# Masked attention stages of a graph network block: fused score passes, half tiles at the start, four accumulator banks, sums on GpSimd

### What is the reference?

```python
def _gat(inp, adj_mask, W, a):
    h = jnp.matmul(inp, W)
    f1 = jnp.matmul(h, a[:F_, 0])
    f2 = jnp.matmul(h, a[F_:, 0])
    e = jax.nn.leaky_relu(f1[:, :, None] + f2[:, None, :], 0.2)
    e = jnp.where(adj_mask[None, :, :] > 0, e, NEG_INF)
    att = jax.nn.softmax(e, axis=2)
    return jax.nn.elu(jnp.einsum('bij,bjf->bif', att, h))
...
out = _gat(jax.nn.relu(out), adj, W_hand, a_hand)
out = jax.nn.elu(out) + residual
return jax.nn.relu(out)
```

### What was edited?

- The two passes of a tile are now `max(s2, -s1) - nbias`, then a reducing pass with `s2quarter` that writes the negated score and its row minimum, which is the bias of the exponential. `s2quarter` is `s2row` times 0.25, half made by VectorE, half by ScalarE. The columns `S1` and `STEEP_S1` of H, and the small operations `below` and `shift`, go.
- For tiles 0 and 1 the first half of the first pass runs before the last score columns are there (`vector_early`).
- The reciprocal of tile t-1 stands between the two passes of tile t.
- All three stages use one order: tiles 0 to 2 by halves, the others whole. The filler transposes after tile 0 go.
- Four accumulator banks (4 to 7). The outputs of tile t are read after the exponential of tile t+4; those of tiles 4 to 7 after the last copy. The next stage's first transpose waits for the outputs of tiles 0 to 5.
- Hand stage: H of the first pair is made before the later score parts, which are split at other tiles; GpSimd makes the sums of tiles 1, 3 and 5, and VectorE's closing operations are in a new order.

```diff
+HALVED = 3
+ACC_RING = 4
-HAND_S2 = ((7, 0, 2), (1, 4, 7), (7, 2, 4), (2, 7, 8))
+HAND_S2 = ((7, 0, 2), (1, 2, 4), (7, 4, 7), (2, 7, 8))
...
+    def scalar_quarter(self, act):
+        act.wait_ge(self.s2_made, PAIRS)
+        act.activation(self.m["s2quarter"][:, HALF:N], self.s2row[:, HALF:N], ACT.Copy, scale=0.25).then_inc(self.quarter_made, 1)
+
+    def vector_steep(self, dve, t, cols=slice(0, N)):
+        dve.scalar_tensor_tensor(out=self.m["y"][:, t % 2, cols], in0=self.s2row[:, cols],
+                                 scalar=self.H[:, t, MINUS_S1:MINUS_S1 + 1], in1=self.nbias[:, t, cols],
+                                 op0=ALU.max, op1=ALU.subtract).then_inc(self.steep_made, 1)
+
+    def vector_early(self, dve):
+        half = slice(0, HALF)
+        dve.wait_ge(self.s2_made, PAIRS // 2)
+        dve.wait_ge(self.H_made, 1)
+        dve.wait_ge(self.w["nbias_made"], NT)
+        self.vector_steep(dve, 0, half)
+        dve.tensor_scalar(self.m["s2quarter"][:, half], self.s2row[:, half], 0.25, None,
+                          ALU.mult).then_inc(self.quarter_made, 1)
+        self.vector_steep(dve, 1, half)
+
     def vector_scores(self, dve, t):
-        one = slice(t, t + 1)
+        if t == 0:
+            dve.wait_ge(self.s2_made, PAIRS)
         if t >= 2:
-            dve.wait_ge(self.pr_made, t - 1)
-        dve.scalar_tensor_tensor(out=self.m["t"][:, t % 2, :], in0=self.s2row[:],
...
+            dve.wait_ge(self.t_made, t - 1)
+            dve.wait_ge(self.H_made, t // 2 + 1)
+        self.vector_steep(dve, t, slice(HALF if t < 2 else 0, N))
+        if t == 0:
+            dve.wait_ge(self.quarter_made, 2)
+        if t >= 1:
+            self.vector_rden(dve, t - 1)
+        dve.wait_ge(self.steep_made, t + 3)
+        dve.tensor_tensor_reduce(self.m["t"][:, t % 2, :], self.m["y"][:, t % 2, :], self.m["s2quarter"][:], -STEEP, HIGHEST,
+                                 ALU.add, ALU.min, self.minus_max[:, t:t + 1]).then_inc(self.t_made, 1)
...
+    def gpsimd_sum(self, pool, t):
+        pool.wait_ge(self.exp2_made, t + 1)
+        pool.wait_ge(self.rest_made, t + 1)
+        pool.tensor_tensor(self.m["part"][:, t, :], self.m["part"][:, t, :], self.m["ev"][:, t, :],
+                           ALU.add).then_inc(self.odd_sum_made, 1)
...
     def vector_hand(self, dve):
+        self.vector_early(dve)
         for t in range(NT):
-            self.vector_max(dve, t)
-            self.vector_shift(dve, t)
             self.vector_scores(dve, t)
...
+        self.vector_sum(dve, 0)
+        self.vector_hand_x(dve, 0)
+        self.vector_sum(dve, 2)
+        self.vector_cut(dve, 6)
+        self.vector_hand_x(dve, 1)
+        self.vector_hand_x(dve, 2)
+        self.vector_sum(dve, 4)
+        self.vector_hand_x(dve, 3)
+        self.vector_hand_x(dve, 4)
+        self.vector_cut(dve, 7)
+        self.vector_hand_x(dve, 5)
+        self.vector_sum(dve, 6)
+        self.vector_hand_x(dve, 6)
+        self.vector_sum(dve, 7)
+        self.vector_hand_x(dve, 7)
...
+    def scalar_stage(self, act):
         for t in range(NT):
             self.scalar_exp(act, t)
-            if t >= 1:
+            if 1 <= t <= HALVED:
+                self.scalar_evacuate_half(act, t - 1, 1)
+            elif t > HALVED:
                 self.scalar_evacuate(act, t - 1)
-            if t >= 2:
-                self.scalar_outs(act, t - 2)
+            if t < HALVED:
+                self.scalar_evacuate_half(act, t, 0)
+            if t >= ACC_RING:
+                self.scalar_outs(act, t - ACC_RING)
         self.scalar_evacuate(act, NT - 1)
+
+    def scalar_hand(self, act):
+        self.scalar_stage(act)
+        for t in range(ACC_RING, NT - 2):
+            self.scalar_outs(act, t)
...
+    def scalar(self, act, early):
+        self.scalar_stage(act)
+        for t in range(ACC_RING, NT - 1):
+            self.scalar_outs(act, t)
+        early(NT)
+        self.scalar_outs(act, NT - 1)
+        early(NT + 1)
...
+    def tensor(self, pe, early, late):
         self.tensor_warm(pe)
         for t in range(NT):
-            self.tensor_turned_halves(pe, t)
-            if t >= 1:
+            self.tensor_turned(pe, t)
+            if 1 <= t <= HALVED:
                 self.tensor_weigh_half(pe, t - 1, 1)
-            self.tensor_weigh_half(pe, t, 0)
+            elif t > HALVED:
+                self.tensor_weigh(pe, t - 1)
+            if t < HALVED:
+                self.tensor_weigh_half(pe, t, 0)
         early(NT)
-        self.tensor_weigh_half(pe, NT - 1, 1)
+        self.tensor_weigh(pe, NT - 1)
         late(NT)
...
         hand.scalar_hand_s2(act, 0)
+        hand.scalar_hand_H(act, 0)
         hand.scalar_hand_s2(act, 1)
...
         hand.scalar_hand_s2(act, 3)
-        for p in range(PAIRS):
+        hand.scalar_quarter(act)
+        for p in range(1, PAIRS):
             hand.scalar_hand_H(act, p)
...
-            return turned, lambda t: psum[:, 4 + t % 2, 0:F], prep, len(preps), own, lambda bank: psum[:, bank, :]
+            return turned, lambda t: psum[:, 4 + (t + 2) % ACC_RING, 0:F], prep, len(preps), own, lambda bank: psum[:, bank, :]
...
                 hand.gpsimd_rest(pool, t, fc.o2m1, fc.o2_made, t // HALF_TILES + 1)
+                if t == NT - 3:
+                    hand.gpsimd_sum(pool, 1)
+                if t == NT - 2:
+                    hand.gpsimd_sum(pool, 3)
+                    hand.gpsimd_sum(pool, 5)
...
                     if t == NT:
+                        pe.wait_ge(gat1.out_made, NT - 2)
                         nxt.tensor_turn(pe, 0)
```

More of the change, by code:

```diff
@@ L55 @@
 LOWEST = -3.0e38
+HIGHEST = 3.0e38
 CLIP = 10.0
@@ L58 @@
 SCORE_SCALE = 1.0 / math.sqrt(D)
-S1, MINUS_S1, STEEP_S1 = F, F + 1, F + 2
-FE = F + 3
+MINUS_S1 = F
+FE = F + 1
 def layout(widths):
@@ L197, in __init__ @@
         self.H = c.sb(f"{tag}_H", [P, NT, FE])
-        self.u = c.sb(f"{tag}_masked_max", [P, NT])
-        self.below = c.sb(f"{tag}_below", [P, NT])
-        self.shift = c.sb(f"{tag}_shift", [P, NT])
+        self.minus_max = c.sb(f"{tag}_minus_max", [P, NT])
         self.den = c.sb(f"{tag}_den", [P, NT])
@@ L206, in __init__ @@
         self.H_made = c.sem(f"{tag}_H_made")
-        self.y_max = c.sem(f"{tag}_y_max")
-        self.below_made = c.sem(f"{tag}_below_made")
-        self.shift_made = c.sem(f"{tag}_shift_made")
+        self.quarter_made = c.sem(f"{tag}_quarter_made")
+        self.steep_made = c.sem(f"{tag}_steep_made")
         self.t_made = c.sem(f"{tag}_t_made")
@@ L226, in __init__ @@
             self.sum_made = c.sem(f"{tag}_sum_made")
+            self.odd_sum_made = c.sem(f"{tag}_odd_sum_made")
     def shares(self, p):
@@ L309, in scalar_products @@
         self.scalar_H(act, p)
-    def vector_max(self, dve, t):
+    def scalar_quarter(self, act):
[5 more added lines that the diff above has]
+                                 op0=ALU.max, op1=ALU.subtract).then_inc(self.steep_made, 1)
@@ L314, in vector_max, with vector_scores @@
+    def vector_early(self, dve):
[7 more added lines that the diff above has]
+        self.vector_steep(dve, 1, half)
+    def vector_scores(self, dve, t):
         if t == 0:
             dve.wait_ge(self.s2_made, PAIRS)
-            dve.wait_ge(self.w["nbias_made"], NT)
@@ L360, in vector_finish, with by_gpsimd, vector_sum, vector_hand_x @@
                                      op0=ALU.add, op1=ALU.add).then_inc(self.x_out, 1)
-        else:
[L362 to L368, removed]
+    def by_gpsimd(self, t):
+        return t % 2 == 1 and t < NT - 1
+    def vector_sum(self, dve, t):
+        dve.wait_ge(self.exp2_made, t + 1)
+        dve.wait_ge(self.rest_made, t + 1)
+        dve.tensor_tensor(self.m["part"][:, t, :], self.m["part"][:, t, :], self.m["ev"][:, t, :],
+                          ALU.add).then_inc(self.sum_made, 1)
+    def gpsimd_sum(self, pool, t):
[3 more added lines that the diff above has]
+                           ALU.add).then_inc(self.odd_sum_made, 1)
+    def vector_hand_x(self, dve, t):
+        if self.by_gpsimd(t):
+            dve.wait_ge(self.odd_sum_made, t // 2 + 1)
+        else:
+            dve.wait_ge(self.sum_made, t // 2 + 1 if t < NT - 1 else HALF_TILES + 1)
+        dve.scalar_tensor_tensor(out=self.x[:, t, :], in0=self.m["part"][:, t, :], scalar=0.0, in1=self.x[:, t, :],
+                                 op0=ALU.max, op1=ALU.add).then_inc(self.x_out, 1)
     def vector_cut(self, dve, t):
@@ L374, in vector_hand @@
     def vector_hand(self, dve):
+        self.vector_early(dve)
         for t in range(NT):
-            self.vector_max(dve, t)
-            self.vector_shift(dve, t)
             self.vector_scores(dve, t)
-            if t >= 1:
-                self.vector_rden(dve, t - 1)
         for t in range(NT - 2):
-            if t == NT - 3:
+            if t == HALF_TILES - 1:
                 self.vector_rden(dve, NT - 1)
             self.vector_cut(dve, t)
[L387 to L407, removed]
```

(109 more changed lines are left out.)

19 lines of the change are left out of this document (removed).

### Where does the old version spend its time?

How to read it: one execution, slowest core, us unless ns; L and a number is a source line. 1 busy time by engine, 2 the same in 40 slices (tenths; PEclk the granted TensorE clock), 3 DMA queues, 4 the chain that set the end, 5 groups by cost and what they waited for, 6 DMA issues and landing times.

```text
span 242.1 us, 4750 instructions; the slowest of 8 cores (241.5 to 242.1 us)
## 1 busy us (share of the span) xinstructions
PE 219.4 (91%) x1706; PEld 168.7 (70%) x1706; DVE 190.3 (79%) x492; ACT 163.4 (67%) x297; POOL 26.1 (11%) x58
## 2 busy tenths in 40 slices
PE   6798999989889898789997799999999999889990
PEld 6543432435354596589995599988888888679990
DVE  2599898999999797699995999970696634599955
ACT  2248999678888566569975588965404324779992
POOL 1510026000001023000031000130000000000050
PEclk9999999999999999999999999999999999999999
DMA  5897354100034300000000000000000000000002
GB/s 130 244 320 265 109 173 133 44 3 0 3 106 145 100 3 0 0 3 0 3 3 1 0 3 0 3 1 0 4 0 0 0 3 0 0 1 3 0 3 87
DMA packets 4759, 11.46 MB, mean 47 GB/s; under 512 B 384, under 2 KB 2432, under 8 KB 4608
## 3 DMA queue, kind: packets, MB, share of 16 engines
q1 hardware_dynamic: 4736, 11.16, 15.2%
HBM read 10.63 MB, written 0.52 MB: 46 GB/s over the span
## 4 chain that ended last, share of the span: by engine, by line
PE 47%; DVE 25%; issue 14%; ACT 9%; DMA 2%; POOL 1%; DVEq 0%; ACTq 0%; POOLq 0%; SPq 0%
PE psum L933 11%; DVE gat_y L319 7%; PE psum L614 6%; PE psum L1258 5%; PE psum L1286 3%; PE psum L1281 3%; PE psum L605 3%; PE psum L766 3%; ACT att_wt L1343 3%; DVE att_wt L1456 2%; DVE ln_stats L118 2%; DMA x<-in_x 2%; PE psum L728 2%; DVE gat_t L335 2%; PE psum L1173 1%
## 5 line engine op out<-in xcount | busy, mean ns | idle before, releaser
L1456 DVE SCALAR_TENSOR_TENSOR att_wt<-att_wt,clip_high 128x1024 f32<-128x1024 f32 x32 | 37.9, 1225 | 2.7 <-ACT att_wt L1343 2.7
L1343 ACT ACTIVATE att_wt<-psum,bounds 128x1024 f32<-128x1024 f32 x32 | 33.9, 1113 | 6.4 <-PE psum L1258 6.4
L933 PE MATMUL psum<-fc_H,clip_high 128*128 128x257 f32 x128 | 29.4, 380 | 0.0
L933 PEld LDWEIGHTS psum<-fc_H,clip_high 128*128 128x128 f32 x128 | 23.7, 190 | 3.2 <-issue 0.2
L319 DVE CUSTOM_DVE_ANT_0 gat_y<-gat_s2row,nbias 128x1024 f32<-128x1024 f32 x16 | 19.3, 1209 | 4.2 <-ACT gat_s2row L300 4.2
L475 ACT ACTIVATE gat_pr<-gat_t,gat_shift 128x1024 f32<-128x1024 f32 x16 | 18.4, 1149 | 5.8 <-DVE gat_shift L339 5.7
L335 DVE SCALAR_TENSOR_TENSOR gat_t<-gat_s2row,gat_H,gat_y 128x1024 f32<-128x1024 f32 x16 | 20.4, 1277 | 0.0
L1258 PE MATMUL psum<-att_qT,att_kT 32*128 32x256 f32 (+1 forms) x192 | 18.3, 480 | 1.8 <-ACT att_wt L1343 1.7
L139 POOL TENSOR_TENSOR ln_rstd<-ln_var_eps,minus_half 128x2 f32<-128x2 f32 (+1 forms) x13 | 10.2, 788 | 83.3 <-DVE ln_var_eps L126 83.3
L567 PE MATMUL psum<-ident,gat_pr 128*128 128x128 f32 x128 | 16.8, 274 | 1.9 <-ACT gat_pr L475 1.9
L879 ACT ACTIVATE fc_ev<-psum,fc_rden 128x256 f32<-128x256 f32 x8 | 3.8, 474 | 20.3 <-DVE fc_rden L827 20.3
(11 more groups left out here) (178 smaller groups left out, 434.7 us busy)
## 6 DMA issues: line engine op xcount, KB each, us to landing
adj<-in_adjT SPq DMA_DIRECT2D x8, 512.0 KB, 7.8
adj<-in_adj SPq DMA_DIRECT2D x8, 512.0 KB, 4.0
later<-in_later SPq DMA_DIRECT2D x1, 1421.5 KB, 14.5
x<-in_x SPq DMA_DIRECT2D x2, 256.0 KB, 3.9
out_x<-x SPq DMA_DIRECT2D x4, 128.0 KB, 1.8
first<-in_first SPq DMA_DIRECT2D x1, 257.0 KB, 4.4
```

Of the source, the lines that this page charges most:

```text
L933: last = pe.matmul(self.acc(t), self.prT[:, j, t * P:(t + 1) * P], self.H[:, j, 2:W2 + 3], start=(j == 0), stop=(j == NT - 1))
L1343: act.activation(self.wt[:, u % WT_RING, 2 * p:2 * p + 2, :], self.scores[:, 2 * p:2 * p + 2, :], ACT.Exp, bias=self.w["minus_clip"][:], s ...
L1456: dve.scalar_tensor_tensor(out=wt, in0=wt, scalar=LOWEST_WEIGHT, in1=high, op0=ALU.max, op1=ALU.min).then_inc(self.wt_made, 1)
```

### How long did it take before?

| | us |
|---|---|
| median of 3 runs | 243.76 (243.71 to 243.86) |
| the profiled execution, its own time | 243.94 |
| its span in the trace, slowest core | 242.1 (cores 241.5 to 242.1) |

### What did the forecast say?

Three engines were taken to fill each tile's 2.65 us equally in steady state, leaving gains only at stage ends: 0.1 + 0.2 + 0.2 = 0.5 us off 243.76, so 243.2 us, range 242.1 to 244.2.

### Did it help?

| | before | after |
|---|---|---|
| median, us (15 executions each, side by side) | 243.86 | 244.43 |
| range, us | 243.66 to 244.65 | 243.93 to 244.96 |
| span of the traced execution, by core | 241.5 to 242.1 | 241.0 to 241.9 |
| time of that execution less its longest span | 1.84 | 2.49 |

A forecast was written before the change was run, and what follows sets the result against it.

The forecast's parts named there:

- three gains at the ends of the masked stages: Ends of the three masked stages: 0.1 us gained in the first, 0.2 in the second, 0.2 in the last.
- No shorter period: Steady state of a masked stage: removing two small VectorE operations per tile (159 and 152 ns) leaves the 2.65 us period.
- First stage: First masked stage: exponential about 0.7 us earlier, but the next stage's first transpose waits for late outputs; 0.1 us gained.
- Second stage: Second masked stage: whole tiles recover what halves cost above 2.66 us per tile, less the late outputs; 0.2 us gained.
- Last stage 0.2 us gained: Hand stage: tile 7's second exponential starts near 238.6 instead of 238.85, with GpSimd making three sums and the cut earlier.
- The last exponential over scores: Hand stage: the new loop starts this exponential about 0.15 us later.
- The delay of tile 7's outputs: Hand stage: two pairs of late outputs delay the outputs of tile 7 by 0.9 us.
- The second exponential of a tile: Hand stage, tile 7: it waited 1.46 us for VectorE's cut, at 238.85; it can start near 238.6.
- The rival named, 244.8 us: Late outputs hold next transposes 0.4 us longer in both early stages, last queue costs 0.3 net; over 0.2% slower: 0.22.
- The sum itself: Whole kernel: gains of 0.1 + 0.2 + 0.2 = 0.5 us of 243.76, predicted as 243.2 us.

### Why was the prediction wrong?

The forecast was 243.2 us, 0.5 us faster, by three gains at the ends of the masked stages. Measured was 244.43 against 243.86 us, 0.57 us slower.

**The main cause** is one that the forecast did not hold: it added up the trace's span alone and put what lies outside it at no change. That is the step that failed. The change takes 16 filler transposes, each a matmul and a weight load, and 6 semaphore waits out of TensorE's recorded instructions (3554 to 3516). In the kernel before, the last 16 KB of program is fetched at about 234 us, with 24 to 39 TensorE instructions still to come; with 38 fewer the fetch stands behind the last instruction. The execution is then longer: the time less the longest span is 2.24 us on average over the 15 executions (12 of them above 2.0), where the kernel before has 1.8 (1.84 in the one execution on this chip whose spans are known, 1.74 to 1.92 in 58 on two others). By their means (244.41 against 243.91 us) the two kernels differ by 0.50 us, and 0.44 of it is this. The rest is no gain in the longest span: it averages 242.17 us, and the mean time before less 1.8 gives 242.11 (an estimate). The 0.13 us that core 0 gained do not show in the longest of eight.

It was shown both ways. With 16 TensorE instructions added in an idle stretch no fetch stood behind the end, and time less span was 1.76 to 1.84 us in all 11 executions. A kernel with two accumulator banks, 6 TensorE instructions longer than the changed one, had neither (1.74 to 1.85 us); with 8 TensorE instructions taken out of it, it had both (up to 2.85 us, above 2.0 in 4 of 11 executions). The traces bear it out in two more ways:

- The fetch sets the time where it ends last. In the two traces of the changed kernel the latest fetch ends at 244.63 and 248.34 us on its core, and these executions took 244.39 and 248.10, in both 0.24 us less (the second is the longest of its eleven; TensorE's granted clock fell in it further than in the others). The longest span plus 1.8 us would be 243.7 and 248.0. In the trace of the two-bank kernel with 8 instructions less, the fetches fall on cores of short span and end by 244.73, and its time is the longest span plus 1.8 us, 245.79.
- The queue of these fetches is TensorE's. From one of them to the next TensorE starts 211 to 323 recorded instructions in the trace of before, 255 on average, and all other engines together 39 to 116.

Why only some cores fetch the last 16 KB (5 and 2 of 8 in the two traces of the changed kernel, all 8 before) is open.

The Trainium skill, "Runtime: NRT & Kernel Launch", section "Instruction fetch mechanics", says that each engine's program is streamed in blocks of 16 KiB, 256 instructions, the next one fetched while the current one runs, and the crossing mostly hidden. The traces agree for TensorE's queue, with pieces of 16 KB and 255 recorded instructions from one to the next; the other queue that fetches program moves pieces of 8 KB (9 in the span). The fetch at 234 us does not show in the time of the kernel before. Behind the last instruction nothing is left to hide it, and where it showed it was 0.2 to 1.0 us.

Inside the span, by the terms of the forecast (for 0.1 + 0.2 + 0.2 us gained, 0.45 + 0.08 - 0.40 = 0.13 was measured on core 0; "scores" is the end of the last copy of column scores that opens a stage):

- "No shorter period, as exponential, reciprocal, reducing pass and exponential form a loop of 2.65 us": the loop exists and closes in 2.61 us, so the exponentials' period did get shorter. From the first exponential of a stage to the last it is 18.2 us, where it was 18.3 to 18.9. It gained little: TensorE starts the transposes of whole tiles 2.66 us apart (114.91, 117.57, 120.23 on core 0) and is again the limit from tile 4 on.
- "First stage: the first exponential 0.7 us earlier, but the late outputs take it back, 0.1 us gained": the first exponential came 0.61 us earlier, and the mechanism was right: the last weighing ended 27.56 us behind the scores where it had been 27.67. But the stage gained 0.45, since another 0.34 us came between that weighing and the next stage's scores. There GpSimd makes the reciprocal root of the layer norm for the last two tiles. In the kernel before it started only when VectorE's scaling of the two tiles before them was through, and now it did not wait for that.

The timeline of the kernel before, VectorE's epsilon and scaling, then GpSimd:

```profile
128.58 0.17 DVE L126 TENSOR_SCALAR ln_var_eps<-ln_mean_var 128x2 f32<-128x2 f32 x1
...
128.66 0.60 DVE L144 TENSOR_SCALAR y<-x,ln_mean_var,ln_rstd 128x128 f32<-128x128 f32 x2
129.24 0.70 POOL L139 TENSOR_TENSOR ln_rstd<-ln_var_eps,minus_half 128x2 f32<-128x2 f32 x1 [2.42 <-DVE ln_var_eps L126]
```

and of the kernel after:

```profile
128.30 0.17 DVE L129 TENSOR_SCALAR ln_var_eps<-ln_mean_var 128x2 f32<-128x2 f32 x1
...
128.38 0.60 DVE L147 TENSOR_SCALAR y<-x,ln_mean_var,ln_rstd 128x128 f32<-128x128 f32 x2
128.62 0.70 POOL L142 TENSOR_TENSOR ln_rstd<-ln_var_eps,minus_half 128x2 f32<-128x2 f32 x1 [2.13 <-DVE ln_var_eps L129]
```

From the start of the epsilon operation to GpSimd's start 0.66 us became 0.32, with the same operations. No run tests it, and why the order came out otherwise is open.

- "Second stage, whole tiles in place of halves, 0.2 us gained": 0.08 was measured to the next scores. Its exponentials were 2.73 us apart and are 2.60, but its last weighing ended 26.92 us behind its scores, before 27.02.
- "Last stage 0.2 us gained": 0.40 us lost, the term that failed inside the span. The last exponential over scores was to start 0.15 us later and started 0.06 earlier. The delay of tile 7's outputs was forecast as 0.9 us and measured as 0.89 (27.58 to 28.47 us behind the scores). What missed is the other half. The second exponential of a tile, part of its `elu`, waits for VectorE's cut, a minimum with 1; that of tile 7 was to start 0.2 us earlier and started 0.22 later (29.66 to 29.88 us). On core 5 the cut in front of it had its input at 237.37 (236.98 + 0.39) and ran at 237.88, because VectorE, in order, still had the sum of tile 4 and the x of tiles 3 and 4 to do. Two of its operations were long as well: that sum of tile 4 took 0.54 us, beside GpSimd's sums, where the median is 0.28, and the cut itself 0.47, where the median is 0.23, beside GpSimd's closing operation of tile 7 (237.70 to 238.27), which the kernel before has too. Behind the exponential came another 0.18 us, as VectorE still had the sum and x of tile 6 to do. The new closing is worth its place all the same: with the old one put back the stage takes 31.87 us instead of 31.10.

The trace of the kernel after, by line: minimum, median and longest of VectorE's sums and of its cuts.

```profile
L377 DVE TENSOR_TENSOR gat_part<-gat_part,gat_ev x5: 277/284/539, 234.9 to 239.0; 128x128 f32<-128x128 f32 x5
```

```profile
L396 DVE TENSOR_SCALAR gat_ev<-gat_ev x8: 214/226/483, 229.7 to 237.9; 128x128 f32<-128x128 f32 x8
```

The Trainium skill, "SBUF — State Buffer", section "Who interferes with whom", says that a VectorE instruction with two inputs in SBUF contends with a GpSimd instruction that reads SBUF. The trace agrees for the sum, 0.54 against 0.28 us beside GpSimd's two sums of 236.44 to 237.40.

- The rival named, 244.8 us, had two parts. Its first, late outputs that hold TensorE's first transpose of the next stage 0.4 us longer, did not happen: on core 0 that transpose starts 25.4 us behind the scores of the first stage and 24.7 behind those of the second, before 25.5 and 25.75. Its second, a queue of outputs that costs the last stage 0.3 us net, did: 0.40 us. With two banks in place of four the same kernel takes 245.64 us where before takes 246.30 on that chip, 0.3% less. Against four banks it gains 0.26 us in the first stage (33.25 to 32.99) and 0.63 in the last (31.10 to 30.47), loses about 0.1 in the second, and has the shorter time outside the span besides.
- The sum itself, 243.76 less 0.5, is 243.26 and was put down as 243.2, which changes nothing.

### What carries over to other kernels?

Subtract the longest span from the time in every execution. Where the difference is not constant, look for DMA behind the last instruction, and check it by adding or removing a few instructions in an idle stretch of the longest program. More accumulator banks shortened the exponentials' run of a stage (18.66 to 18.22 us) but queued the reads of the outputs behind the last tile (28.02 to 28.47 us for the last one); count that queue where nothing follows to hide it. Closing work moved to GpSimd made a VectorE operation beside it longer (0.28 to 0.54 us), and the gain must be counted net of it.

### What did the runs show of the hardware that was not expected?

- A 16 KB program fetch behind the last instruction started 1.0 to 1.8 us after it and took 0.9 to 1.4 us, on 2 to 5 of 8 cores of a trace. In the two traces where it ended last, the time was the end of the fetch less 0.24 us; over all executions of such kernels it was up to 1.05 us above longest span plus 1.8.
- Longest span plus 1.74 to 1.92 us was the time in all 58 executions of before on two chips, at longest spans from 242.8 to 245.1 us.
- VectorE's closing sums on 128x128 took up to 0.54 us where GpSimd ran beside them, against 0.28.
- One chip granted TensorE 0.94 over the unmasked stage on four cores (1.00 on the first chip) for the same program; from the scores of the second masked stage to those of the last took 79.2 us on these cores against 76.5, 2.7 us more.
